# Half of each batch's tokens picked on chip by one-hot products in a top-k attention and two-expert FFN kernel

**Profiler page.** One profiled execution on the slowest core, in us unless ns is written; L12 is line 12 of the kernel. 1 busy time (PEld: TensorE's weight loads), 2 busy tenths in 40 slices (PEclk: granted clock), 3 DMA queues, 4 the chain that ended last, 5 costly groups with the idle time before them and its releaser, 6 DMA issues.

```text
span 146.2 us, 2560 instructions
## 1 busy us (share of the span) xinstructions
PE 128.1 (88%) x673; PEld 98.6 (67%) x673; DVE 98.3 (67%) x346; ACT 79.1 (54%) x176; POOL 68.0 (47%) x99
## 2 busy tenths in 40 slices
PE   6998846769899775999999999999999999999970
PEld 4665424336645544887867887889878898888860
DVE  0199999999977999959999997334243163333530
ACT  3159980749996984569258518344146263543300
POOL 6018906889746799797887435202200001020022
PEclk9999997555899999999999999999999999999996
DMA  2899998021000022010131010320210000000001
GB/s 37 284 348 374 404 401 313 9 73 36 0 0 0 4 73 73 4 36 0 36 88 62 0 38 0 116 73 36 72 36 7 0 0 36 4 29 5 0 2 36
DMA packets 6157, 11.50 MB, mean 79 GB/s; under 512 B 959, under 2 KB 3391, under 8 KB 6144
## 3 DMA queue, kind: packets, MB, share of 16 engines
q1 hardware_dynamic: 4960, 8.94, 17.9%
q0 software_dynamic: 816, 2.12, 4.1%
q10 hardware_dynamic: 368, 0.30, 0.6%
HBM read 9.10 MB, written 2.38 MB: 78 GB/s over the span
## 4 chain that ended last, share of the span: by engine, by line
PE 62%; DVE 14%; ACT 8%; DMA 6%; issue 3%; POOL 3%; POOLq 1%; SPq 0%; DVEq 0%; ACTq 0%
PE gu_ps L381 27%; PE y_ps L413 12%; PE gu_ps L373 5%; DVE left L758 5%; DVE top L748 4%; PE ht_ps L391 4%; DMA sorted_rows<-rows,dest 3%; PE y_ps L285 3%; DMA ux<-sorted_rows 3%; ACT gu_hi L563 3%; PE y_ps L406 2%; PE gu_ps L311 2%; PE mix_ps L331 2%; POOL sorted_rows L956 1%; PE xt_ps L352 1%
## 5 line engine op out<-in xcount | busy, mean ns | idle before, releaser
L976 POOL DMA_INDIRECT out_dram<-o,ux x9 | 9.3, 1036 | 47.8 <-DVE o L850 45.4
L748 DVE MAX8 top<-left 128x8 f32<-128x256 f32 x72 | 26.4, 404 | 0.0
L833 DVE SCALAR_TENSOR_TENSOR h<-gu_ps,w2r,silu 128x512 f32<-128x512 f32 x12 | 9.0, 750 | 25.0 <-PE gu_ps L381 25.0
L598 ACT ACTIVATE silu<-gu_ps,ux 128x512 f32<-128x512 f32 x18 | 12.4, 686 | 24.8 <-PE gu_ps L381 23.3
L758 DVE MATCH_REPLACE8 left<-top,left 128x256 f32<-128x256 f32 x64 | 25.4, 400 | 0.0
L914 POOL TENSOR_TENSOR gu_lo<-gu_raw,gu_hi 128x512 fp32r<-128x512 f32 x16 | 19.9, 1272 | 5.1 <-DVE sig L772 5.1
L381 PE MATMUL gu_ps<-gu_hi,xt_hi 128*128 x64 | 20.9, 408 | 0.2 <-DVE h L833 0.2
L381 PE MATMUL gu_ps<-gu_hi,xt_lo 128*128 x64 | 20.2, 397 | 0.0
L381 PE MATMUL gu_ps<-gu_lo,xt_hi 128*128 x64 | 20.1, 395 | 0.0
L285 PE MATMUL y_ps<-zeros 128*128 128x256 bf16 x81 | 14.5, 356 | 1.1 <-DVE zeros L860 1.1
L413 PE MATMUL y_ps<-d_hi,ht_hi 128*128 x48 | 14.4, 300 | 0.0
(11 more groups left out here) (122 smaller groups left out, 242.5 us busy)
## 6 DMA issues: line engine op xcount, KB each, us to landing
gu_raw<-w_gate_up_dram SPq DMA_DIRECT2D x8, 512.0 KB, 10.6
d_raw<-w_down_dram SPq DMA_DIRECT2D x8, 256.0 KB, 10.7
ux<-sorted_rows SPq DMA_DIRECT2D x9, 130.0 KB, 2.1
rows<-x_dram SPq DMA_DIRECT2D x1, 768.0 KB, 8.8
rows<-x_dram SPq DMA_DIRECT2D x1, 256.0 KB, 4.4
h<-gate_w_dram ACTq DMA_DIRECT2D x1, 256.0 KB, 6.4
ctx_sb<-ctx_t_dram SPq DMA_DIRECT2D x1, 192.0 KB, 5.8
out_dram<-o,ux POOLq DMA_INDIRECT x9, 2.4
```

The lines of the kernel that those rows point to most:

```text
L598: nc.scalar.activation(silu[:, n % 2, :], gu_ps[2 * (n % 2)][:, :], ACT.Silu, scale=ux[:, n // G % NUX, RSTD:RSTD + 1]).then_inc(silu_read ...
L748: ins = nc.vector.max(top8[:, n % 2, r, :], of)
L833: nc.vector.scalar_tensor_tensor(out=h[:, n % 2, :], in0=gu_ps[2 * (n % 2) + 1][:, :], scalar=w2r[:, u:u + 1], in1=silu[:, n % 2, :], op0= ...
L976: nc.gpsimd.indirect_dma_start(out=out[:, :], out_offset=bass.IndirectOffsetOnAxis(ap=ux[:, u % NUX, ID:ID + 1].bitcast(U32), axis=0), in_ ...
```

**Timings so far.**

| | before |
|---|---|
| time, median of 3 runs (range) | 147.97 us (147.88 to 148.61) |
| the profiled execution: time, span | 147.96 us, 146.2 us |
| PE busy | 128.1 us (88%) x673 |
| VectorE (DVE) busy | 98.3 us (67%) x346 |
| ScalarE (ACT) busy | 79.1 us (54%) x176 |
| GpSimd (POOL) busy | 68.0 us (47%) x99 |
| PE zeros matmuls (L285) | 14.5 us, x81 |
| chain that ended last | PE 62%, DVE 14%, ACT 8%, DMA 6%, issue 3%, POOL 3% |

**Task.**

```python
def attn(h, adj, Wq, Wk, gamma_raw):      # h = ctx, adj = layernorm(x)
    sim = (Q @ K^T summed over 4 heads) / (sqrt(16) * 4)          # 256 x 256 per batch
    thr = top_k(sim, 76)[..., -1:]                                # per row
    A = sigmoid(sim) * (sim >= thr)
    A = (A + A.T) * 0.5
    g = sigmoid(gamma_raw)
    return (1 - g) * adj + g * A

def ffn(z, gate_w, w_gate, w_up, w_down):  # z = layernorm(x)
    probs = softmax(z @ gate_w.T)
    sel = argmax(probs)                                           # one of two experts per token
    y = (silu(z @ w_gate[sel].T) * (z @ w_up[sel].T)) @ w_down[sel].T
    return y * probs[sel]

x = x + attn(ctx, layernorm(x), ...)
x = x + ffn(layernorm(x), ...)
```

**Patch.**

- Each batch now yields one unit of 128 tokens of whichever expert has at least 128 of its 256 (major). Its rows are picked straight from SBUF: VectorE makes one-hot matrices (hot) from the destinations, TensorE multiplies rows by them into the transposed layout, with rstd and margin in two further columns (pick). These are units 0, 1, 3 and 5. The other tokens are sorted through DRAM as before; sorted_rows has 640 rows instead of 1152. The picked unit's rows are still read back from DRAM for the residual and the store.
- The running front of the sort is moved by small GpSimd steps (move_front); counts go to a corner of xt_ps.
- ScalarE writes x with its norm straight into mix_ps (mix_x is gone; PSUM is cleared once by zeros).
- Projections and similarities of batch 3 come before the mix of batch 0. Pieces of the gate/up weights come in another order.
- Unit 1's first half uses plain fp32. Projections down use plain fp32 up to unit 4. Units 3 and 4 have their products on GpSimd (before: VectorE), and all splits of the down weights are on GpSimd (before: half on VectorE).
- The order of PE, ScalarE and GpSimd up to unit 4 is written out by hand.

```diff
+    WARM = (13, 22, 20, 22, 8, 4)
+    ORDER = (2, 3, 6, 7, 0, 1, 4, 5)
...
-            def mix_x(t):
...
+            def pick(b):
+                pe.wait_ge(row_ready, R * (b + 1))
+                pe.wait_ge(rstd2_ready, 2 * (b + 1))
+                pe.wait_ge(hot_ready, R * (b + 1))
+                for r in range(R):
+                    pe.matmul(xt_ps[:, PICKED:PICKED + 2], hot[:, r, :], rows[:, R * b + r, RSTD:RSTD + 2],
+                              start=(r == 0), stop=False, skip_group_check=True)
+                for k in range(KD):
+                    for r in range(R):
+                        mm = pe.matmul(xt_ps[:, P * k:P * (k + 1)], rows[:, R * b + r, XC + P * k:XC + P * (k + 1)], hot[:, r, :],
+                                       start=False, stop=(r == R - 1), skip_group_check=True)
+                mm.then_inc(xt_ready, 1)
...
             def up(n, e):
+                if n == G + 1:
+                    pe.wait_ge(gu_lo_ready, PIECES // 2)
+                if n == G + 2:
+                    pe.wait_ge(gu_lo_ready, PIECES)
...
             def down(n, e):
-                    if not vector(u):
+                    if not late(u):
...
+            up(0, expert[0])
+            up(1, expert[0])
+            transpose_h(0)
+            down(0, expert[0])
+            mix_kept(1)
+            transpose_h(1)
+            down(1, expert[0])
+            count_before(1)
+            pick(1)
+            expert[1] = major_of(1)
+            up(2, expert[1])
+            subtract_x(1)
+            up(3, expert[1])
+            transpose_h(2)
+            transpose_x(2)
+            schedule.arrive(1)
+            expert[2] = schedule.expert()
+            down(2, expert[1])
+            subtract_x(2)
+            up(4, expert[2])
+            transpose_h(3)
+            mix_kept(2)
+            up(5, expert[2])
+            transpose_h(4)
+            down(3, expert[1])
+            count_before(2)
+            down(4, expert[2])
+            pick(2)
+            transpose_h(5)
+            expert[3] = major_of(2)
+            subtract_x(3)
+            down(5, expert[2])
+            up(6, expert[3])
+            up(7, expert[3])
+            transpose_h(6)
+            transpose_x(4)
+            schedule.arrive(2)
+            expert[4] = schedule.expert()
+            down(6, expert[3])
+            mix_kept(3)
+            subtract_x(4)
+            up(8, expert[4])
...
             def destinations(t, n):
...
+                for i in range(R * t, R * (t + 1)):
+                    nc.vector.tensor_scalar(hot[:, i % R, :], column[:, :], dest_f[:, i:i + 1], minus_first[:, t:t + 1],
+                                            ALU.subtract, ALU.is_equal).then_inc(hot_ready, 1)
...
+            def move_front(t):
+                pool.wait_ge(hot_ready, R * t + 1)
...
+            h_of(1)
+            rstd_of_x1(1)
+            sort_rows(1)
+            move_front(1)
+            split_gate_up(5)
+            h_of(2)
+            split_gate_up(6)
+            h_of(3)
+            split_gate_up(7)
+            add_y(0)
+            store(0)
...
+            h_of(4)
+            scale_of_x(3)
+            rstd_of_x1(2)
+            h_of(5)
+            sort_rows(2)
+            move_front(2)
+            add_y(1)
+            store(1)
+            split_down(0)
+            split_down(1)
+            add_y(2)
+            store(2)
+            split_down(2)
+            h_of(6)
```

More of the change, by code:

```diff
@@ L110, in xattn_ffn_kernel @@
         zeros = sb("zeros", [P, N], BF16)
-        token_i = sb("token_i", [P, B * R], I32)
-        token = sb("token", [P, B * R])
+        token_i = sb("token_i", [P, R], I32)
+        in_batch = sb("in_batch", [P, R])
+        token = sb("token", [P, R])
         from_back = sb("from_back", [P, B * R])
         sel = sb("sel", [P, B * R], BF16)
-        earlier = sb("earlier", [P, B, 3], BF16)
         place = sb("place", [P, B * R])
+        dest_f = sb("dest_f", [P, B * R])
         dest = sb("dest", [P, B * R], U32)
+        front = sb("front", [P, B + 1])
+        front_step = sb("front_step", [P, B])
+        behind = sb("behind", [P, B])
+        minus_first = sb("minus_first", [P, B])
+        major = sb("major", [1, B], I32)
+        first1 = sb("first1", [1, B], I32)
         count1 = sb("count1", [1, B], I32)
@@ L213, in __init__ @@
             def __init__(self, eng):
-                self.eng, self.front = eng, 0
+                self.eng, self.front, self.taken = eng, 0, 0
             def arrive(self, b):
@@ L232, in passed @@
[L232 to L237, removed]
+                n1 = eng.value_load(count1[0:1, b:b + 1], min_val=0, max_val=P * (b + 1))
+                self.full = held(eng, (P * (b + 1) - n1) // P, 0, b + 1)
+                if b == B - 1:
+                    self.begun = held(eng, (P * B - n1 + P - 1) // P, 0, B)
+                return n1
@@ new lines, in of_expert_0, with passed, expert @@
+            def of_expert_0(self):
+                if self.taken >= B - 1:
+                    return held(self.eng, (self.begun - self.front - (self.taken - B + 1) + BLOCKS - 1) // BLOCKS, 0, 1)
+                return held(self.eng, (self.full - self.front + BLOCKS - 1) // BLOCKS, 0, 1)
+            def passed(self, z):
+                if self.taken < B - 1:
+                    self.front = held(self.eng, self.front + z, 0, self.taken + 1)
+                self.taken += 1
+            def expert(self):
+                z = self.of_expert_0()
@@ L238, in expert, with block @@
                 expert = held(self.eng, 1 - z, 0, 1)
-                self.passed(u, z)
+                self.passed(z)
                 return expert
[L242 to L247, removed]
+            def block(self):
+                if self.taken >= B - 1:
+                    block = held(self.eng, self.front + self.taken - B + 1, 0, BLOCKS - 1)
+                    self.taken += 1
+                    return block
+                z = self.of_expert_0()
+                block = held(self.eng, self.front + (1 - z) * (BLOCKS - 1 - self.taken), 0, BLOCKS - 1)
+                self.passed(z)
@@ L255, in _ @@
             sp.dma_start(rows[:, 0:R, XC:XC + D], x_tiles[:, 0:R, :]).then_inc(x_in, 16)
-            for i in range(PIECES):
+            for i, piece in enumerate(ORDER):
                 if i == 1:
@@ L264, in _, with load @@
+            def load(u, row):
+                if u >= NUX:
+                    sp.wait_ge(out_stored[u - NUX], 16)
+                sp.dma_start(ux[:, u % NUX, :], sorted_rows[bass.ds(row, P), :]).then_inc(u_in[u], 16)
             schedule = Schedule(sp)
             for b in range(B):
-                n1 = schedule.arrive(b)
[L267 to L277, removed]
+                units = SEGMENTS[b]
+                sp.wait_ge(first_ready, b + 1)
+                first = sp.value_load(first1[0:1, b:b + 1], min_val=0, max_val=SORTED - P)
+                sp.wait_ge(sorted_in[b], 16 * R)
@@ new lines, in _ @@
+                load(units[0], first)
+                n1 = schedule.arrive(b)
+                for u in units[1:]:
+                    if u == UNITS - 2:
+                        sp.wait_ge(u_in[units[0]], 16)
+                        sp.wait_ge(pad_ready, 2)
+                        hole = sp.snap(P * B - n1, min_val=0, max_val=P * B)
+                        sp.dma_start(sorted_rows[bass.ds(hole, P), :], pad[:, :]).then_inc(pad_in, 16)
+                        sp.wait_ge(pad_in, 16)
+                    load(u, schedule.block() * P)
@@ L312, in similarities, with clear_mix, mix_kept @@
                               start=True, stop=True).then_inc(sim_ready, 1)
-            def mix_x(t):
-                pe.wait_ge(ln_mixed, t + 1)
[L317 to L326, removed]
+            def clear_mix():
+                for r in range(R):
+                    mm = pe.matmul(mix_ps[:, r, :], zeros[:, 0:P], zeros[:, :], start=(r == 0), stop=True, skip_group_check=True)
+                mm.then_inc(mix_cleared, 1)
+            def mix_kept(t):
+                pe.wait_ge(ln_mixed, t + 1)
                 pe.wait_ge(kept_ready, t + 1)
@@ L337, in count_before @@
                 pe.wait_ge(sel_ready, t + 1)
-                pe.wait_ge(x1_added, R * (t + 1))
+                if t:
+                    pe.wait_ge(xt_free, SEGMENTS[t][0])
                 two = sel[:, R * t:R * (t + 1)]
-                counts = mix_ps[:, 0, 0:3]
+                counts = xt_ps[:, COUNTS:COUNTS + 3]
                 pe.matmul(counts[:, 0:2], before[:, :], two, start=True, stop=False, skip_group_check=True)
-                pe.matmul(counts[:, 0:3], ones[:, :], earlier[:, t, :], start=False, stop=False, skip_group_check=True)
                 pe.matmul(counts[:, 1:3], ones[:, :], two, start=False, stop=False, skip_group_check=True)
@@ L364, in up @@
                     pe.wait_ge(h_ready, n - 1)
[L365 to L368, removed]
+                if whole(n):
```

(237 more changed lines are left out.)

303 lines of the change are left out of this document (138 added, 165 removed).

**Effect.** New time over old: 1.106, so slower.

| | before | after |
|---|---|---|
| time, median of 4 runs (range) | 148.29 us (147.88 to 149.57) | 164.59 us (163.53 to 166.68) |
| the profiled execution: time, span | 147.96, 146.2 us | 164.33, 162.6 us |
| ratio, 95% interval | | 1.106 (1.096 to 1.116) |
| PE busy | 128.1 us | 138.2 us |
| GpSimd (POOL) busy | 68.0 us | 85.0 us |

The kernel is 16.3 us slower.

A forecast was written before the change was run, and what follows sets the result against it. TensorE was taken to wait for ranking and DRAM until unit 1, then be busy almost without a gap to unit 5; -8 +2.7 +3.5 +4 gave about +2 us, taken as +1: 148.8 us, range 142.5 to 152.5.

The forecast's parts named there:

- Unit 1 at about 50 us, 8 us earlier: Start of unit 1: picking batch 1's unit on chip starts it about 2 us after its destinations (48.06 us), 8 us earlier.
- Unit 0 as slack: Ahead of unit 1: unit 0 also starts earlier, but VectorE's ranking comes between, so nothing was counted for it.
- TensorE's extra work of 2.7 us: TensorE: four down-projections back to 1.76 us (1.4), unit 1's first half in fp32 (0.7), two picks net (0.6).
- The wait of unit 2 for the last gate/up split: GpSimd's last gate/up split ends near 62.5 us; TensorE would be at unit 2 at 59: 3.5 us lost.
- Product 6 (the product of unit 3's first half) late on GpSimd, a loss of 4 us: GpSimd, with added products, down splits and small steps, has product 6 near 87 us; TensorE wants it at 83.
- Batch 3 kept near 87 us: The unit 2 wait delays batch 2's mix; its destinations come near 73 us, then 12.6 us of ranking before batch 3.
- The sum, +2.2 us on unit 5: Start of unit 5: -8 +2.7 +3.5 +4, about +2 us, less what is hidden; +1 was taken.
- the rest, from unit 5 to the end: The four last units and the store take a fixed 43.4 us.

**Why the prediction was wrong.**

The forecast was 148.8 us, a range of 142.5 to 152.5 us, with chances of 0.38 for faster, 0.14 for the same and 0.48 for slower. Measured: 164.59 us. The main cause of the loss is GpSimd's serial queue: with the computing of the weights' low parts taken off it, and TensorE's instructions kept, the kernel took 152.4 us, 12.2 of the 16.3 us lost. About 1 us of that may be VectorE, which GpSimd's instructions held up (the last section has it); the two weren't separated. The second cause is the prologue: with batch 3's projections and similarities put back behind the mix of batch 0 it took 160.0 us. With both it took 150.6 us.

- **Unit 1 at about 50 us, 8 us earlier: failed, it began at 58.15.** The step took batch 1's destinations from the kernel before (48.06 us); they came at 54.74. The way from there to unit 1 did shrink, from 9.8 to 3.4 us, where 2 were forecast. But VectorE's first mix came at 29.05 in place of 24.64 us, since TensorE has batch 3's projections and similarities in front of it, and 20 zeros matmuls in place of 14, at half the clock (0.50 granted from 18 to 24 us; in the kernel before the half clock came later, 0.51 from 24 to 34 us); and the second mix at 51.42 in place of 44.55, since it stands behind unit 0's first projection, which waited 2.6 us for GpSimd's product 0. With the prologue's old order alone put back unit 1 began at 51.6 us.
- **Unit 0 as slack, since VectorE's ranking comes between: failed, and the trace before already spoke against it.** There VectorE had batch 1 masked at 41.46 us, and TensorE came to its mix at 43.62, behind the first half of unit 0. The change puts that mix behind two halves of unit 0, a transpose and a projection, and GpSimd's product 0 in front of the transpose. Before (TensorE, VectorE), then after (TensorE):

```profile
39.92 3.70 PE gu_ps L373 x8
43.62 0.89 PE mix_ps L331 x8
40.58 0.88 DVE L772 SCALAR_TENSOR_TENSOR sig<-sim,top,sig 128x256 f32<-128x256 f32 x2
```

```profile
45.43 0.66 PE L428 MATMUL ht_ps<-ident,h 128*128 128x128 f32 x4 [2.56 <-POOL h L1130]
```

- **TensorE's extra work of 2.7 us: mis-sized.** TensorE's busy time between units 1 and 5 rose by 7.6 us, and by 5.5 us even with GpSimd relieved and the prologue back. A pick took 1.34 us, unit 1's fp32 half 4.7 us (58.15 to 62.88, granted clock 0.66) where 3.5 were counted, and a projection behind a wait 3.44 us in place of 1.73; the sum had all of them at full speed.
- **The wait of unit 2 for the last gate/up split: right in kind, less in size.** 2.2 us where 3.5 were forecast, but at 72.6 us and not at 62.5, as it inherits the late sort of batch 1.
- **Product 6 (the product of unit 3's first half) late on GpSimd, a loss of 4 us: right in kind.** TensorE waited 2.84 us and lost 1.7 us more in the projection after it. With products 6 and 7 moved ahead of stores and splits the kernel took 1.081 times as long as the kernel before, in place of 1.106.
- **Batch 3 kept near 87 us: failed.** Batch 2's destinations, forecast near 73 us, came at 82.14. The ranking then took nearly its time (13.3 us to 95.44, against 12.6), and the mask behind it 5.2 in place of 0.9 us. Nothing in the sum had an instruction of one engine depend on what another runs. On this path the mask cost nothing in the changed kernel itself, since TensorE came later still; once product 6 was moved forward, it was the wait that ended last (2.4 us).
- **The sum, +2.2 us on unit 5: it was +16.5.** 8.3 us of the error are unit 1, the other 6.0 lie between units 1 and 5. The two waits on GpSimd were found, but each was placed on a timetable in which the ones ahead of it had not moved anything. That the rest, from unit 5 to the end, stays as it was is right: 43.3 us against 43.4.

What the change is meant to bring is real: with only the prologue's old order put back unit 1 begins at 51.6 us, 6.3 us before the kernel before, and with GpSimd relieved as well at 51.05. Even then the kernel takes 150.6 us, ratio 1.011 (1.002 to 1.019), as the stretch from unit 1 to 5 is 9.6 us longer. 5.5 us of that are TensorE's busy time; how it divides among picks, fp32 projections and the clock was not tested. 4.1 us are idle time, and the forecast had no term for it: TensorE stands for 3.9 us ahead of projections and waits for ScalarE, four times for its copy of the transposed product, where the order written by hand has the projection right behind the transpose. Whether another order would win this back wasn't tested either.

**What to carry to other kernels.**

An engine that is half busy can still set the pace: look at what stands in its queue ahead of the one small result that the busy engine waits for, and count each item at the length the trace gives it. In a hand-ordered schedule, work that looks like slack isn't slack if something on the critical path stands behind it in the same queue; sum such a change from the start of the kernel, not from the time at which the old kernel reached the changed place. A projection that stands right behind the transpose it needs also waits for the copy between them. Where GpSimd runs long elementwise streams, keep them away from the moments at which VectorE does the few instructions that others wait for, not only from the longest one.

**What the hardware showed that was not expected.**

VectorE's mask, two instructions of 128x256 fp32 with both tensors in SBUF, took 0.88 us with GpSimd quiet and 2.67, 1.98 and 5.23 us for batches 1, 2 and 3 beside GpSimd's tensor_tensor instructions. (In the kernel before GpSimd waited for the mask of batch 1, which took 0.88 us; the change dropped that wait.) Making GpSimd wait for the mask of batch 3 brought it from 5.05 to 0.88 us, with nothing else edited. The max8 and match_replace instructions of the ranking, which read one tensor, kept their 0.40 us beside the same GpSimd work.

The Trainium skill, "SBUF — State Buffer", section "Who interferes with whom", says that a VectorE instruction with two SBUF inputs contends with a GpSimd instruction that reads SBUF; its section "Summary: rules for kernel authors" adds that the second to come is fully blocked until the first finishes. At batch 1 the trace agrees:

```profile
45.63 2.67 DVE L914 SCALAR_TENSOR_TENSOR sig<-sim,top,sig 128x256 f32<-128x256 f32 x2
45.33 2.68 POOL L1059 TENSOR_TENSOR gu_lo<-gu_raw,gu_hi 128x512 fp32r<-128x512 f32 x2
47.97 1.46 POOL L1130 TENSOR_TENSOR h<-h,silu 128x512 f32<-128x512 f32 x1
```

The two instructions of the mask took 1.25 and 1.49 us, each ended 0.3 us behind one of GpSimd's, and GpSimd's next one was then longer, 1.46 us in place of 1.27: the engines took turns. At batch 3 they didn't. The first instruction of the mask started at 95.44 us and took 4.84, while GpSimd ran four back to back from 95.06 to 99.98, each at its usual 1.26: here the blocked instruction didn't get its turn when one GpSimd instruction ended. An instruction with a single input of 128x2 elements, a tensor_scalar, was held in the same way (5.35 us beside GpSimd's four); the section "Who interferes with whom" counts tensor_scalar among those that can, on conditions, take the shared ports, and so few elements made no difference here. In all five such cases in these traces (4.66 to 5.35 us) GpSimd had come to its four instructions straight from an indirect DMA; whether that matters, or what else decides between taking turns and holding on, was not tested.

TensorE's clock followed its waits: after it had stood for most of 94.7 to 97.6 us, the granted clock was 0.68 on average from 97.6 to 103.0 us (1.2 GHz for part of it, 2.4 GHz being full speed), and a projection of 1.73 us took 3.44. A wait of 2.8 us cost 4.5.
